# The fourth choice of a mixture of experts' combine goes from VectorE to ScalarE and GpSimd

**Trace summary.** One profiled execution on the slowest core, in us unless ns is written; L12 is line 12 of the kernel. 1 busy time (PEld: TensorE's weight loads), 2 busy tenths in 40 slices (PEclk: granted clock), 3 DMA queues, 4 the chain that ended last, 5 costly groups with the idle time before them and its releaser, 6 DMA issues. The chain is left out here.

```text
span 1042.2 us, 23426 instructions
## 1 busy us (share of the span) xinstructions
PE 977.3 (94%) x9050; PEld 812.1 (78%) x9050; DVE 770.7 (74%) x1945; ACT 567.1 (54%) x1454; POOL 242.4 (23%) x214
## 2 busy tenths in 40 slices
PE   2987999999999999999999877898999999999995
PEld 2986878878888888788788546887878888888873
DVE  4799999999999999999999973886512222222498
ACT  0398797899779888788987941111002232222000
POOL 3022113122312221231223211376711111111000
PEclk9999999999999999999999988998999999999998
DMA  7825535645563466456354726834358999965596
GB/s 271 314 80 192 213 135 185 244 158 192 184 245 116 168 236 210 154 185 244 148 189 181 211 87 247 327 146 146 125 210 299 363 351 353 360 218 201 222 373 225
DMA packets 89593, 226.86 MB, mean 218 GB/s; under 512 B 12162, under 2 KB 27086, under 8 KB 78986
## 3 DMA queue, kind: packets, MB, share of 16 engines
q1 hardware_dynamic: 80944, 211.66, 56.7%
q0 software_dynamic: 7680, 13.31, 3.4%
q10 hardware_dynamic: 858, 0.40, 0.1%
HBM read 174.81 MB, written 62.65 MB: 228 GB/s over the span
## 5 line engine op out<-in xcount | busy, mean ns | idle before, releaser
L581 ACT ACTIVATE L<-L,cum_s 128x128 f32<-128x128 f32 x1024 | 310.8, 394 | 13.2 <-DMA L<-cum_rows 13.2
L1085 PE MATMUL bank<-xnT,win 128*128 128x131 f32 (+1 forms) x2304 | 275.0, 278 | 8.5 <-DMA win<-in_L_attn_W_in 7.5
L1085 PEld LDWEIGHTS bank<-xnT,win 128*128 128x128 f32 x2304 | 267.5, 193 | 14.0 <-DMA win<-in_L_attn_W_in 7.7
L591 ACT ACTIVATE L<-L 128x2048 f32<-128x2048 f32 x64 | 121.9, 1905 | 0.1
L1225 PE MATMUL bank<-wout,y 128*128 128x512 f32 x256 | 117.2, 601 | 1.9 <-DVE y L893 1.9
L741 DVE SCALAR_TENSOR_TENSOR cvx<-bank,hw,cvx 128x128 f32<-128x128 f32 x384 | 112.6, 345 | 5.1
L1898 DVE SCALAR_TENSOR_TENSOR tg<-tg,bank 128x256 f32<-128x256 f32 x32 | 13.5, 421 | 136.5 <-ACT tg L1673 136.5
L775 DVE TENSOR_TENSOR L<-L,cbm 128x2048 f32<-128x2048 f32 x48 | 110.2, 2297 | 2.8 <-ACT L L591 2.8
L497 POOL TENSOR_TENSOR L<-L,cbm 128x2048 f32<-128x2048 f32 x16 | 74.2, 4635 | 99.2 <-ACT L L591 99.2
L1225 PEld LDWEIGHTS bank<-wout,y 128*128 128x128 f32 x256 | 47.7, 192 | 54.8 <-issue 52.5
L1181 PE MATMUL bank<-L,xd 128*32 128x128 f32 x2048 | 81.2, 277 | 0.0
(11 more groups left out here) (250 smaller groups left out, 1573.6 us busy)
## 6 DMA issues: line engine op xcount, KB each, us to landing
L<-cum_rows SPq DMA_DIRECT2D x64, 1024.0 KB, 6.8
made_rows<-zeros SPq DMA_DIRECT2D x16, 1024.0 KB, 6.6
w1s<-in_L_ffn_w SPq DMA_DIRECT2D x32, 512.0 KB, 4.8
w3s<-in_L_ffn_w SPq DMA_DIRECT2D x32, 512.0 KB, 6.4
w2s<-in_L_ffn_w SPq DMA_DIRECT2D x32, 512.0 KB, 7.2
w1s<-made_rows SPq DMA_DIRECT2D x16, 1024.0 KB, 7.8
slot_rows<-zeros SPq DMA_DIRECT2D x16, 520.0 KB, 3.8
win<-slot_rows SPq DMA_DIRECT2D x32, 260.0 KB, 5.3
```

The source lines that it names most:

```text
L581: ins = nc.scalar.activation(row, row, ACT.Relu, scale=-1.0, bias=cum_s[:, n % 2, q * PH + h:q * PH + h + 1])
L591: nc.scalar.activation(L[:, q, :, :], L[:, q, :, :], ACT.Exp, scale=-1.0).then_inc(l_rd[q], 1)
L1085: ins = nc.tensor.matmul(into[:, t * wide:(t + 1) * wide], win[:, k, c0 + t * P:c0 + (t + 1) * P], xnT[:, n % 2, k, HALO - halo:HALO + P], ...
```

**Starting point.**

| what | us |
|---|---|
| time, median of 3 runs (lowest to highest) | 1046.2 (1044.15 to 1050.19) |
| the profiled execution's own time | 1043.96 |
| its span in the trace | 1042.2 |
| TensorE matmul busy (share of the span) | 977.3 (94%) |
| VectorE busy | 770.7 (74%) |
| ScalarE busy | 567.1 (54%) |
| GpSimd busy | 242.4 (23%) |

**Task.**

```python
x = x + _L0_attn_ref(_layernorm(x), ...)
...
topk_idx, topk_w = _gate(x, gate_w, gate_bias)              # 4 choices per token
h = silu(einsum('ech,ehf->ecf', buf, w1)) * einsum('ech,ehf->ecf', buf, w3)
ob = einsum('ecf,efh->ech', h, w2)
y = ob[flat_e, minimum(slot, CAP - 1)]                      # a row for each (token, choice)
out = (y.reshape(n, K, H) * topk_w[:, :, None]).sum(1)      # K = 4: the combine
shared = silu(x @ shared_gate) * (x @ shared_up) @ shared_down
x = x + out + shared
```

**Modification.** ScalarE multiplies the fourth choice's row by its weight, in place in the loaded buffer. GpSimd adds that product to the base row. VectorE's combine waits for GpSimd and does the other three choices. ScalarE's multiplications stand in its program between the tanh operations of the late chunks' gates.

```diff
@@ gpsimd, after the scatters of the experts' outputs
+            for i in range(CHUNKS):
+                on.wait_ge(base_ld[i // 4], 16 * 4)
+                on.wait_ge(scaled_rd, i + 1)
+                nc.gpsimd.tensor_tensor(base_row(i), base_row(i), got(i)[:, (TOPK - 1) * HID:TOPK * HID], ALU.add)\
+                    .then_inc(fourth_rd, 1)
@@ scalar
-            for c in range(EARLY + 1, CHUNKS):
-                tanh_gate(c)
+
+            def scale_fourth(i):
+                on.wait_ge(got_ld[i % 4], 16 * (i // 4 + 1))
+                fourth = got(i)[:, (TOPK - 1) * HID:TOPK * HID]
+                nc.scalar.activation(fourth, fourth, ACT.Copy, scale=wk[:, ORDER[i], TOPK - 1:TOPK]).then_inc(scaled_rd, 1)
+
+            for c, rows in zip(range(EARLY + 1, CHUNKS + 1), ((0, 1), (2, 3, 4), (5, 6, 7), (8, 9, 10), (11, 12), (13, 14, 15))):
+                for i in rows:
+                    scale_fourth(i)
+                if c < CHUNKS:
+                    tanh_gate(c)
@@ vector
             def combine(i):
                 c, mine = ORDER[i], base_row(i)
-                on.wait_ge(base_ld[i // 4], 16 * 4)
                 on.wait_ge(got_ld[i % 4], 16 * (i // 4 + 1))
-                for k in range(TOPK):
+                on.wait_ge(fourth_rd, i + 1)
+                for k in range(TOPK - 1):
                     ins = nc.vector.scalar_tensor_tensor(out=mine, in0=got(i)[:, k * HID:(k + 1) * HID],
                                                          scalar=wk[:, c, k:k + 1], in1=mine, op0=ALU.mult, op1=ALU.add)
-                    if k < TOPK - 1 or c >= EARLY:
+                    if k < TOPK - 2 or c >= EARLY:
                         own.then(ins)
```

More of the change, by code:

```diff
@@ L1428, in moe_stage @@
         v_set = sem("v_set"); v_own = sem("mv_own"); g_own = sem("mg_own")
-        xnT_ps = sem("m_xnT_ps"); lg_ps = sem("lg_ps"); cnt_ps = sem("cnt_ps"); g_ps = sem("g_ps"); gu_ps = sem("gu_ps")
+        xnT_ps = sem("m_xnT_ps"); scaled_rd = sem("scaled_rd"); fourth_rd = sem("fourth_rd"); lg_ps = sem("lg_ps"); cnt_ps = sem("cnt_ps"); g_ps = sem("g_ps"); gu_ps = sem("gu_ps")
         dn_ps = sem("dn_ps"); xeT_ps = sem("xeT_ps"); gue_ps = sem("gue_ps"); dne_ps = sem("dne_ps")
```

**Estimate beforehand.** VectorE set the end before; after the change, loads were to bind: last landing at 1027.5 to 1030 us plus 7.4 us ends the span at 1035 to 1037.4, not 1042.2. Forecast 1040.0 us, 8 in 10 between 1035.5 and 1045.0.

**Effect.** The kernel needs nearly the same time, 0.34% more.

The changed kernel takes 1049.49 us (median), the kernel before 1045.94 in the same series. The ratio is 1.0034, with a 95% interval of 1.0019 to 1.0048: slower by a third of a per cent, where a gain of 6 us was forecast, and above the range. The profiled execution took 1050.41 us, its span is 1048.7.

What follows compares the result with a forecast made beforehand.

Steps and rivals of the forecast that it cites:

- the first chunk's 1.9 us: Start of the last stage: ScalarE's pass, GpSimd's add and hops, counted only for the first chunk, leaving 10.4 us gain.
- the 12.3 that it took off VectorE's path: VectorE's combine: 16 of 64 multiply-adds go, at 0.77 us each, so 12.3 us leave the path.
- The rival: GpSimd's adds against VectorE's multiply-adds in SBUF: 1.2 us hold-up each, 19 us in all, about 1053 us; chance 0.06.
- The loads that were to bind: The 16 loads of 1 MB keep DMA engines full until 1030 us; last chunk lands at 1027.5 to 1030 us.
- 7.4 us behind it: After the last landing: ScalarE 0.6, GpSimd 1.2, multiply-adds 2.3, PSUM add 0.7, hops 0.2, store 2.4 us.
- The two new steps: Ahead of each chunk's combine: a ScalarE pass of about 0.6 us and a GpSimd add of about 1.2 us.

**Why the prediction was wrong.**

**The main cause.** GpSimd's adds hold up VectorE's multiply-adds. VectorE has 16 multiply-adds less, 16 x 0.744 = 11.9 us. But 13 of the 48 that are left come due while a GpSimd add runs, and take 1.4 to 1.8 us instead of 0.75, so the 48 are busy for 47.5 us where 48 x 0.75 = 36.0 would do. That gives 11.5 of the 11.9 us back. The longer chain ahead of each combine (ScalarE's pass, then GpSimd's add) then makes the balance negative: VectorE starts 2.3 us behind the landing of the first chunk's rows and not 0.1, and waits 2.5 us more for later chunks. Behind VectorE's end GpSimd's own late end adds 1.5 us (last paragraph of this section). The traces of the kernels and of the four experiments, in us (busy time with the number of instructions in brackets; all but the last column are of single executions, the last is over all timed ones):

| kernel | multiply-adds (and VectorE's adds of the fourth choice) | first instruction behind the first landing | later waits | first landing to VectorE's end | VectorE's end to the span's end | time against before |
|---|---|---|---|---|---|---|
| before | 47.6 (64) | 0.1 | 0 | 59.5 | 2.4 | |
| changed | 47.5 (48) | 2.3 | 2.5 | 63.4 | 3.9 | +0.34% |
| before, with 16 GpSimd adds beside it | 59.7 (64) | 0.1 | 0 | 71.6 | 2.4 | +1.15% |
| changed, GpSimd's add left out, and the fourth choice with it | 35.8 (48) | 0.9 | 2.9 | 51.2 | 2.4 | -1.06% |
| changed, a memset in the add's place, so without the fourth choice too | 36.0 (48) | 2.2 | 5.6 | 55.5 | 5.0 | -0.30% |
| changed, VectorE adding ScalarE's product | 47.0 (48 + 16) | 0.9 | 0 | 59.3 | 2.4 | same |

With a memset of the add's length in the add's place, which keeps the chain and takes the hold-up away, the kernel is faster than before by 0.30%; with the add it is slower by 0.34%. So the hold-up turns a small gain into a loss. It is the largest part of what was missed and not all of it: with the memset the gain is some 3 us, where 5 to 7 were forecast.

**The step that failed: idle engines taken as free.** The prediction said that ScalarE and GpSimd are idle in this stage, so that only the first chunk's 1.9 us on them counts. It read GpSimd's empty row as free time. That GpSimd and VectorE could hinder each other it named as the way to the other side, and it gave a kernel slower by over 0.5% a chance of 0.06. The measured +0.34% lies within 0.5%, which had a chance of 0.37, but no sum of the prediction leads there: 11.5 us came back of the 12.3 that it took off VectorE's path. An idle engine is free only if it doesn't take what the busy one needs. The trace of the kernel before had shown that. The timeline of VectorE near 596 us:

```profile
595.78 5.02 DVE L813 SCALAR_TENSOR_TENSOR sz<-tz,sz 128x512 f32<-128x512 f32 x1
```

and the timeline of GpSimd there, in the same kernel:

```profile
595.48 4.78 POOL L497 TENSOR_TENSOR L<-L,cbm 128x2048 f32<-128x2048 f32 x1 [5.77 <-ACT L L591]
```

`sz<-tz,sz` has two inputs in SBUF, and it took 5.02 us: it ended at 600.80, 0.54 us behind GpSimd's 4.78 us instruction. The same instruction at 325.12 us, with GpSimd idle, took 0.68:

```profile
325.12 0.68 DVE L813 SCALAR_TENSOR_TENSOR sz<-tz,sz 128x512 f32<-128x512 f32 x1
```

What the adds already in the kernel do to their neighbours gives a price for the new ones. The Trainium skill, page "SBUF — State Buffer", section "Who interferes with whom", states the rule: "A DVE instruction with two SBUF inputs contends with a GpSimd instruction that reads SBUF, not with one that only writes it". The runs agree on both halves: the multiply-adds take 990 ns in the mean beside the adds and 751 ns beside the memset.

**The rival was named, but its price was too high.** The prediction's rival said that each add holds VectorE up for its whole 1.2 us, 19 us in all, and a time of 1053 us; its mechanism is the one that the runs show. Measured were 11.5 / 16 = 0.72 us an add in the changed kernel and 0.76 with adds beside the kernel before. An add that starts while a multiply-add runs costs less than its length, because VectorE ends that one meanwhile; and some adds fall where VectorE waits, or where it reads PSUM. In the run with 16 adds beside the kernel before, the latter looks so in GpSimd's timeline:

```profile
1004.37 1.27 POOL L1612 TENSOR_TENSOR win<-win 128x512 f32<-128x512 f32 x1 [4.43 <-DMA w1s<-made_rows]
```

and in VectorE's:

```profile
1004.86 0.69 DVE L1821 SCALAR_TENSOR_TENSOR hT<-tg,bank 128x512 f32<-128x512 f32 x1
1005.46 3.10 DVE L1916 SCALAR_TENSOR_TENSOR w3s<-w1s,wk,w3s 128x512 f32<-128x512 f32 x4
```

The instruction at 1004.86 lies wholly inside the add's 1004.37 to 1005.64, has one input in PSUM, and takes its usual 0.69 us.

**The loads that were to bind.** The prediction put the last chunk's landing at 1027.5 to 1030 us, 47 to 50 us behind the first, and the end of the span 7.4 us behind it. In the changed kernel the last rows landed only at 1038.4 us, 57.1 us behind the first, because VectorE freed buffers late, and VectorE had no wait left after 1021.13. With the add left out they landed last at 1029.7 us, 47.3 us behind the first, and the span ended at 1036.0: so the loads run as forecast where neither the hold-up nor the add's time is in the chain. With a memset in the add's place they landed last 50.3 us behind the first, just outside the forecast.

**The two new steps were mis-sized.** ScalarE's pass took 0.72 us, not 0.6, and GpSimd's add alone 1.26, not 1.2; where it met a running multiply-add, up to 1.82. The prediction counted them once at the start, for the first chunk, and once at the end, for the last. The run with a memset shows that they also return as 5.6 us of later waits, against 2.9 without GpSimd in the chain: with four buffers a longer hold of each one delays the loads behind it.

**The end of GpSimd's program was put at nothing.** The prediction let the span end with the last store, 2.4 us behind VectorE. But each engine ends its program with a DRAIN, and GpSimd's ends about 7.9 us behind GpSimd's last instruction. The rows of that line in the changed kernel (count, ns shortest/median/longest, first and last start):

```profile
L1314 POOLq EVENT_SEMAPHORE  x2: 17/17/17, 1048.5 to 1048.6; - x2
...
L1314 POOLq DRAIN  x1: 9230/9230/9230, 1039.2 to 1039.2; - x1
...
L1314 SPq DRAIN  x1: 7/7/7, 1047.0 to 1047.0; - x1
```

and in the kernel before, where GpSimd was done long ahead of the end:

```profile
L1314 POOLq DRAIN  x1: 9108/9108/9108, 972.4 to 972.4; - x1
```

In the changed kernel SyncE, which issues the stores, was done at 1047.0 us. GpSimd's last add ended at 1040.5, and its DRAIN only at 1039.2 + 9.2 = 1048.4: 1.5 us of that execution's time. With a memset in the add's place the tail is 2.6 us longer than before, and takes as much from that run's gain. In these two traces the changed kernel is 3.9 + 1.5 = 5.4 us longer from the first landing to the end. The medians differ by less, 3.6 us; single executions of the changed kernel lie between 1043.2 and 1057.3 us.

**What to carry to other kernels.**

Before work goes from VectorE to an idle GpSimd, ask what VectorE runs meanwhile: if its instructions have two SBUF inputs and GpSimd's reads SBUF, much of the work isn't moved, it is only done elsewhere while VectorE waits (here 11.5 of 11.9 us). Look in the trace for a VectorE instruction of one line and shape whose longest duration is far above its median, and for a GpSimd instruction that ends shortly ahead of it; that gives a price before anything is built. A stage at the end of a pipeline of few buffers pays for each new step in the chain from landing to release, not only at the first buffer. And an engine that was done early and now works until the end brings the end of its own program with it: here GpSimd's DRAIN, 7.9 us behind its last instruction.

**What the runs showed of the hardware.**

- A VectorE multiply-add of 128x512 with both data inputs in SBUF that came due during a GpSimd add of the same size ended 0.55 us behind that add; so did all 13 in the changed kernel and all 13 in the kernel before with adds beside it (1.65 us in place of 0.76 as a rule). A 128x512 one behind a GpSimd instruction of 4.78 us took 5.02 us and ended 0.54 us behind it. So it is a wait for the other instruction's end, not a slower rate.
- A VectorE instruction of the same size with one input in PSUM, wholly inside a GpSimd add, took its usual 0.69 us.
- GpSimd is held up too: its add took 1.26 us alone and up to 1.82 us beside multiply-adds.
- A GpSimd memset of 128x1400 (1.27 us) beside the same multiply-adds cost neither side anything: 751 ns, and 1.26 to 1.27 us.
- ScalarE wasn't touched by either: its 16 passes took 0.72 us each in every run that had them.
- GpSimd's closing DRAIN took 9.1 to 9.4 us and ended 7.9 us behind its last instruction in all six kernels. Where that was later than the last store's landing, the span ended with it (1.5 us later in the changed kernel, 2.6 us with the memset).
